# Output transposes of an attention and feed-forward layer in bf16 instead of f32

## What was changed

The two buffers `outT` hold bf16 instead of f32. The transposes use the bf16 identity, and write to the bf16 view of the same two PSUM banks, of which they fill the first 512 of 1024 elements. The number of instructions and the order of the work stay.

```diff
-    outT0 = at("outT0", [128, 512], F32, A0 + 11264)
-    outT1 = at("outT1", [128, 512], F32, A0 + 13312)
+    outT0 = at("outT0", [128, 512], BF16, A0 + 11264)
+    outT1 = at("outT1", [128, 512], BF16, A0 + 13312)
...
-                                 e.transpose(o, s, eye_f[:]),
+                                 e.transpose(o, s, eye_b[:]),
...
-                pv3 = tp.rearrange("p (j cc) -> p j cc", j=4)
+                pv3 = tp[:, 0:512].rearrange("p (j cc) -> p j cc", j=4)
...
-                pend[0] = (ot, pf4 if oc % 2 == 0 else pf5,
+                pend[0] = (ot, pb4 if oc % 2 == 0 else pb5,
                            pb4 if oc % 2 == 0 else pb5, t_st, oc)
```

## What the kernel has to compute

```python
# x: (2, 8192, 2048); attention over the 16 heads of one token, not over tokens
xn = _layernorm(x, axis=-1)
...
scores = jnp.einsum('bshd,bstd->bsht', q, k) / jnp.sqrt(jnp.asarray(Dh, x.dtype))
probs = jax.nn.softmax(scores, axis=-1)
attn = jnp.einsum('bsht,bstd->bshd', probs, v).reshape(B, S, H * Dh)
return attn @ Wo.T                                  # 2048 x 2048
...
gate = jax.nn.silu(_qlinear(x, wq_gate, s_gate))    # 2048 -> 5632, int8-like weights
up = _qlinear(x, wq_up, s_up)
return _qlinear(gate * up, wq_down, s_down)         # 5632 -> 2048
...
x = x + _L0_attn_ref(xn, ...) + _L0_ffn_ref(xn, ...)
```

## Baseline

| | us |
|---|---|
| timed runs, two | 3669.66 and 3714.68, median 3692.17 |
| the profiled execution, its own time | 3142.53 |
| its span on the slowest core (core 2) | 3140.7 |
| TensorE matmuls busy | 2979.3 (95% of the span) |
| VectorE busy | 411.5 (13%) |
| ScalarE busy | 525.7 (17%) |
| mean granted TensorE clock, share of full speed | 0.971 |

### Its profile

The page is one execution under the profiler, slowest core; times in us unless marked ns, Lnnn a source line. Parts: engine busy times, 40 slices in busy tenths (PEclk is TensorE's granted clock), DMA queues, the critical chain, the costliest instruction groups (busy, mean ns, idle before and its releaser), DMA issues.

```text
span 3140.7 us, 34287 instructions; the slowest of 8 cores (3130.6 to 3140.7 us)
## 1 busy us (share of the span) xinstructions
PE 2979.3 (95%) x14127; PEld 1391.7 (44%) x14387; DVE 411.5 (13%) x957; ACT 525.7 (17%) x809; POOL 159.6 (5%) x306
## 2 busy tenths in 40 slices
PE   4999999999999999999949999999999999999998
PEld 2444454444444444444424444544444444444443
DVE  3001170000000001010131101700000000001010
ACT  4000072221122100000040001722211221000000
POOL 0000000000000001000000000000000000000000
PEclk9999979999999999999969999699999999999999
DMA  5221201222122244463462222012122122434543
GB/s 136 81 81 67 81 15 59 76 81 77 71 81 81 73 154 151 142 227 141 163 158 69 79 81 74 8 68 81 67 81 81 68 80 72 181 134 172 208 147 145
DMA packets 50071, 321.13 MB, mean 102 GB/s; under 512 B 5817, under 2 KB 5872, under 8 KB 22272
## 3 DMA queue, kind: packets, MB, share of 16 engines
q0 software_dynamic: 42816, 268.59, 24.0%
q1 hardware_dynamic: 4672, 33.56, 3.5%
q10 hardware_dynamic: 2432, 16.78, 1.9%
HBM read 209.85 MB, written 16.78 MB: 72 GB/s over the span
## 4 chain that ended last, share of the span: by engine, by line
PE 91%; DMA 3%; ACT 2%; DVE 2%; issue 2%; ACTq 0%; DVEq 0%; POOL 0%; POOLq 0%
PE p L597 39%; PE p L424 21%; PE p L697 19%; PE p L682 7%; PE p L391 1%; PE pb L649 1%; DMA dwst<-wd 1%; ACT xn_b L329 1%; DMA xbuf<-x 1%; PE pb L466 1%; PE p L705 1%; DVE rs L551 1%; PE p L517 0%; PE pb L524 0%; DMA wst<-wo 0%
## 5 line engine op out<-in xcount | busy, mean ns | idle before, releaser
L597 PE MATMUL p<-xnT,wst 128*128 128x512 bf16 x5518 | 1211.8, 380 | 6.3 <-issue 0.4
L597 PEld LDWEIGHTS p<-xnT,wst 128*128 128x128 bf16 x5632 | 551.1, 98 | 666.6 <-issue 3.3
L424 PE MATMUL p<-xnT,wst 128*128 128x512 bf16 x3010 | 661.9, 380 | 3.6 <-issue 0.4
L697 PE MATMUL p<-actT,dwst 128*128 128x512 bf16 x2760 | 618.6, 381 | 14.4 <-DMA dwst<-wd 11.4
L424 PEld LDWEIGHTS p<-xnT,wst 128*128 128x128 bf16 x3072 | 300.9, 98 | 364.2 <-issue 3.3
L697 PEld LDWEIGHTS p<-actT,dwst 128*128 128x128 bf16 x2816 | 275.8, 98 | 348.2 <-issue 19.4
L682 PE MATMUL p<-attnT,wst 128*128 128x512 bf16 x996 | 230.1, 381 | 8.9 <-DVE lo_b L399 4.0
L617 DVE TENSOR_TENSOR actT<-gate_b,up_b 128x512 bf16<-128x512 bf16 x176 | 74.9, 425 | 1149.5 <-ACT up_b L612 1149.5
L606 ACT ACTIVATE gate_b<-p,sgT 128x512 bf16<-128x512 f32 x176 | 120.9, 687 | 491.1 <-PE p L597 491.1
L612 ACT ACTIVATE up_b<-p,suT 128x512 bf16<-128x512 f32 x176 | 120.9, 687 | 474.4 <-PE p L597 474.4
L709 ACT ACTIVATE outT<-p 128x512 f32<-128x512 f32 x64 | 38.2, 597 | 898.6 <-PE p L682 898.6
(11 more groups left out here) (70 smaller groups left out, 880.1 us busy)
## 6 DMA issues: line engine op xcount, KB each, us to landing
wst<-wgu POOLq DMA_DIRECT2D x88, 1024.0 KB, 5.0
dwst<-wd POOLq DMA_DIRECT2D x128, 704.0 KB, 4.1
wst<-wo POOLq DMA_DIRECT2D x32, 1024.0 KB, 6.0
wst<-wq POOLq DMA_DIRECT2D x16, 1024.0 KB, 5.3
wst<-wk POOLq DMA_DIRECT2D x16, 1024.0 KB, 5.2
wst<-wv POOLq DMA_DIRECT2D x16, 1024.0 KB, 5.4
out_nat<-x SPq DMA_DIRECT2D x4, 4096.0 KB, 20.0
y<-out_nat SPq DMA_DIRECT2D x8, 1024.0 KB, 9.9
```

Of the source, the lines that this page charges most:

```text
L424: e.matmul(o, s, r, start=stt, stop=sp),
L597: e.matmul(o, s, r, start=stt, stop=sp),
L697: e.matmul(o, s, r, start=stt, stop=False),
```

## Expected

TensorE was taken to bound each output-phase iteration; cheaper transposes would save 0.06 to 0.16 us, 64 times, say 7 us plus some tenths at four tails, scaled to 8 us: from 3692 to 3684 us, range 3645 to 3715.

## Measured

New time over old: 0.9951, so close to no change.

The kernel after takes 3131.89 us (median of 13 executions), the kernel before 3148.48 us (median of 12). The ratio is 0.9951, with a 95% interval of 0.9939 to 0.9963: of 3148 us that is 15.4 us saved, between 11.6 and 19.2. The change made the kernel faster, by half a per cent. The ratio leaves out executions in which one die had a lower granted clock than the other (0.80 against 0.97 in one of 3717.46 us); the two of before that were known at the time of the prediction (3669.66 and 3714.68 us) are as long as these, but their clocks are not on record.

The account below looks back on a forecast made before the run.

Parts of the forecast that it names:

- the path: Output phase, 64 iterations: TensorE bounds each; bf16 for VectorE or ScalarE buys nothing except at the uncovered token-half tails.
- the price of a bf16 transpose: Output-phase transposes L649: four bf16 take 0.43 us, 0.11 each, against up to 0.59 in f32; saves 0.06 to 0.16 an iteration.
- about one weight load: Transposes in TensorE's queue: each bf16 one was said to stand at 0.11 us, the cost of about one weight load.
- The count of 64: Output-phase iterations taken to save time: two chunks, two token halves, sixteen column blocks; 4 to 10 us, say 7.
- The row behind the 0.43 us: Four bf16 transposes of the same shape, 2011.75 to 2012.18 us from their start to the next group's, taken as the price.
- the level of the time: Whole kernel: timed runs of 3692 us against a span of 3141, saving scaled to 8 us, so 3684 us predicted.
- Within 2%: Whole kernel: the change leaves the time within 2% of before, either way; chance 0.95.
- The way to the other side: TensorE's waits for down weights (11.4 us) grow and the clock falls, paying the saving back about three times: 3708 us.

## Afterwards

### Why the prediction was right in its mechanism and wrong in its size

**Main cause.** The kernel became 15.4 us faster (11.6 to 19.2) because the four 128x128 transposes of an output block hold TensorE for 0.24 us in bf16 where they held it for 0.49 us in f32. This happens 60 times on the path that sets the end: 56 times at 0.26 us an iteration and four times at 0.24 us in a tail, 15.5 us. With f32 transposes put back and the bf16 buffers kept, the kernel took 3147.08 us, as before (ratio 0.9989 [0.9963, 1.0015]). With bf16 transposes and f32 buffers it took 3127.30 us (0.9946 [0.9927, 0.9966]), as with the whole change (3131.89 us, 0.9951).

**Right: the path.** The forecast was that TensorE's order of work sets the pace and that the engines which write and read the buffer buy nothing. ScalarE's copy kept its 597 ns, VectorE's combination its 751 ns, and its final addition, now reading bf16 from PSUM, its 681 ns. Doubling the bf16 transposes made the iteration 0.22 us longer (13.60 to 13.82 us) and the kernel about 12 us slower (fastest executions 3127.95 and 3139.92 us), so TensorE's queue time does pass into the run.

**Wrong: the price of a bf16 transpose, the term that halved the sum.** The prediction put four bf16 transposes at 0.43 us, 0.11 us each, "about one weight load", and so a saving of 0.06 to 0.16 us an iteration, 7 us in all. Measured were 0.24 us for the four, 0.06 each, and 0.25 to 0.26 us saved an iteration. The count of 64 was a little high: in each token half one group is followed by a wait for VectorE that takes up what it saves (0.49 us before, 0.74 after), which leaves 60. The row behind the 0.43 us came from the attention phase, and it was read without its clock. Busy time by stretch in the kernel before (window, its length, busy time and count of each engine, then the granted clock, the DMA share and GB/s):

```profile
431.00:434.00 3.00, 2.71 (x22) 1.60 (x23) 2.49 (x10) 2.14 (x5) 0.00 (x0) 1.00 0.00 0
436.00:444.00 8.00, 8.00 (x60) 5.80 (x59) 6.20 (x22) 6.21 (x12) 0.00 (x0) 0.50 0.00 1
2008.00:2018.00 10.00, 9.97 (x72) 6.75 (x69) 7.81 (x28) 8.00 (x16) 0.00 (x0) 0.51 0.01 2
3100.00:3126.00 26.00, 25.84 (x119) 11.65 (x120) 1.35 (x2) 1.19 (x2) 1.05 (x2) 1.00 0.24 83
```

The row of the 0.43 us, at 2011.75 us, stands at a granted clock of 0.51, close to the lower level of 1.2 GHz, the output phase at 1.00, 2.4 GHz. A price for one was taken from the other. The right price was in the same trace. Timeline of TensorE in the first attention phase of the kernel before, where the clock was 1.00 (431 to 434 us), and from 436 to 444 us, where it was 0.50:

```profile
431.78 0.38 PE L486 MATMUL p<-pT_s,vT_s 128*128 128x128 bf16 x4
432.00 0.39 PE L512 MATMUL p<-Kb,Qb 128*128 128x128 bf16 x4
432.32 0.39 PE L517 MATMUL p<-mkB,mkA 9*128 9x512 bf16 x1
432.64 0.40 PE L524 MATMUL pb<-eye_b,Vb 128*128 128x128 bf16 x4
433.26 0.81 PE L466 MATMUL pb<-eye_b,p_b 128*128 128x128 bf16 x4 [0.22 <-DVE p_b L562]
...
440.27 0.61 PE L524 MATMUL pb<-eye_b,Vb 128*128 128x128 bf16 x4
440.67 0.63 PE L466 MATMUL pb<-eye_b,p_b 128*128 128x128 bf16 x4
```

L524, four bf16 transposes, is busy for 0.40 us at full clock, exactly as L649 is after the change, and 0.61 at half clock. L486, four matmuls of the same shape, hands over after 0.22 us (431.78 to 432.00). The short waits for VectorE (0.22 us before L466 at 433.26) stand just ahead of the fall of the clock. "TensorE: Matmul & The Clock Gate" in the Trainium skill, section "Back-to-back issue gap", gives N/1.2 ns between matmuls of N columns at the low clock and N/2.4 + 2.5 at the high one, for matmuls without the weight loads between them; for 128 columns that is 107 and 56 ns. By that rule the trace agrees, though each transpose here has its own load, with 108 ns (0.43 us for the four at 2011.75) and 60 ns. The same section of that page of the Trainium skill gives about 81 ns at 128 columns for a stream with a weight load before each matmul; the 60 ns measured here lie below that.

**Wrong: weight load as the pace.** That a bf16 transpose costs "about one weight load" (98 ns) doesn't hold at full clock. The loads and transposes of line 649, kernel after (ns, minimum/median/maximum):

```profile
L649 PEld LDWEIGHTS pb<-eye_b,outT x256: 95/98/99, 1142.6 to 3113.4; 128*128 128x128 bf16 x128
L649 PE MATMUL pb<-eye_b,outT x256: 216/219/230, 1142.6 to 3113.5; 128*128 128x128 bf16 x128
```

The same, kernel before:

```profile
L649 PEld LDWEIGHTS pb<-eye_f,outT x256: 137/141/143, 1141.8 to 3127.5; 128*128 128x128 f32 x128
L649 PE MATMUL pb<-eye_f,outT x256: 272/273/331, 1141.8 to 3127.6; 128*128 128x128 f32 x128
```

Four loads of 98 ns each take 0.23 us together, so they overlap. In f32, halving the loaded columns took only 0.010 us off the 0.129 us from one transpose to the next, and halving the streamed columns, with the rows, took 0.050. The same page of the Trainium skill, section "Weight-path perf modes — Fast Weight Load (FWL) and DoubleRow", says that the fast load is off for FP32. The 141 against 98 ns agree with that, but the kernel with half the loaded columns, whose load took 111 ns and whose step fell by only 0.010 us, suggests that it explains little of the gain.

**Wrong: the level of the time.** 3684 us was built on the two timed executions, median 3692 us, with the saving scaled up to match. The profiled execution of 3142.53 us was at hand, and the later executions stood by it: the median of 12 is 3148.48 us, the fastest 3142.26. From 3142.53 us, less 16 us for 64 groups at 0.25 us, the forecast would have been 3127 us; the median after is 3131.89 us, the profiled execution 3128.03. The range, 3645 to 3715, followed the two executions and missed; what made these two so long is not shown. "Within 2%" held.

**The way to the other side did not come.** Longer waits for the down weights were to pay the saving back. Averaged over the eight cores they were 8.5 us before and 10.7 after, so at most 2.2 us were paid back. Nor do they go with the shorter iteration: with the f32 transposes put back they averaged 11.0 us, with bf16 transposes and f32 buffers 8.1. The mean granted clock stayed at 0.97. Each of these is one profiled execution of a kernel.

**Open.** From the start of the last f32 transpose to the next product it took 0.10 us with whole transposes, 0.14 with the streamed columns and the rows halved, and 0.16 with the loaded columns halved too. With 64 rows the product's first weight load no longer started ahead of its first matmul, with 128 rows it did (by 0.11 us); why was not found. It does not bear on the main cause, since the change leaves the shapes alone. Nor was it tested how much of an f32 transpose's price goes with the rows, or with the type of its output.

### What to carry to other kernels

Where TensorE set the pace, a bf16 transpose in place of an f32 one was worth about 0.06 us each at full clock (groups of four, 128x128), if the result may be rounded to bf16; count how many lie on the path. Take the price of an operation only from a row whose granted clock is that of the stretch you want to change: look up both stretches before you subtract. Where timed executions lie far from the profiled one, give the forecast as a difference, and take the level from the execution whose trace you read.

### What the runs showed of the hardware that was not expected

- In a group of four, 128x128 transposes took 0.129 us from one to the next in f32 and 0.060 in bf16, a little over twice. Per streamed column that makes, as an estimate, 0.050 us / 64 = 0.8 ns in f32 (with the rows halved too), and at most 0.060 us / 128 = 0.5 ns in bf16.
- After f32 transposes the next product started 0.10 to 0.16 us after the start of the last one (0.14 and 0.16 where they had 64 rows), after bf16 ones 0.06.
- VectorE took 751 ns to scale and add a 128x512 block from f32 PSUM whether it wrote f32 or bf16, and 681 ns for the addition whether PSUM held f32 or bf16. ScalarE's copy from PSUM took 597 ns with either output.
